# The flag read, its branch and the small products of an eight-core low-rank plus fp8 layer, put in another order

**Trace summary.** How to read it: one execution, slowest core, us unless ns; L and a number is a source line. 1 busy time by engine, 2 the same in 40 slices (tenths; PEclk the granted TensorE clock), 3 DMA queues, 4 the chain that set the end, 5 groups by cost and what they waited for, 6 DMA issues and landing times.

```text
span 237.3 us, 2584 instructions; the slowest of 8 cores (232.9 to 237.3 us)
## 1 busy us (share of the span) xinstructions
PE 217.6 (92%) x999; PEld 169.9 (72%) x999; DVE 140.5 (59%) x210; ACT 105.9 (45%) x101; POOL 25.4 (11%) x19
## 2 busy tenths in 40 slices
PE   0479999999989999999999999999999999897993
PEld 0347787788868888888878877878788788574442
DVE  0136535917673852876886998782255064389772
ACT  2546575378756338791590349030300120087610
POOL 0000000002124403232400000000001001006000
PEclk9999999999999999999999999999999999999999
DMA  4999970450699980724504220000000302149994
GB/s 66 317 294 331 343 265 7 162 185 10 185 255 310 294 354 21 256 98 177 180 0 177 90 86 3 0 0 0 0 3 0 88 1 42 68 133 303 208 282 142
DMA packets 10961, 34.03 MB, mean 143 GB/s; under 512 B 1600, under 2 KB 2112, under 8 KB 10944
## 3 DMA queue, kind: packets, MB, share of 16 engines
q1 hardware_dynamic: 9504, 30.48, 38.5%
q0 software_dynamic: 864, 3.21, 6.3%
q10 hardware_dynamic: 576, 0.11, 0.5%
HBM read 31.70 MB, written 2.10 MB: 142 GB/s over the span
## 4 chain that ended last, share of the span: by engine, by line
PE 72%; DVE 12%; DMA 8%; SPq 3%; issue 2%; ACT 1%; DVEq 0%
PE h_ps L442 40%; DMA w_land<-in_W 8%; PE h_ps L537 6%; PE h_ps L460 6%; PE h_ps L669 5%; PE side L427 4%; DVE sq_sum L912 2%; DVE tok_max L906 2%; DVE weight_q L1155 2%; PE h_ps L605 2%; SPq L314 1%; SPq L310 1%; DVE q L1143 1%; DVE weight_maxima L950 1%; DVE h_own L1141 1%
## 5 line engine op out<-in xcount | busy, mean ns | idle before, releaser
L442 PE MATMUL h_ps<-w_hi,x_hi 128*128 128x512 f32 x496 | 121.7, 396 | 11.9 <-ACT w_hi L730 9.3
L442 PEld LDWEIGHTS h_ps<-w_hi,x_hi 128*128 128x128 f32 x496 | 94.0, 191 | 33.5 <-issue 13.2
L906 DVE TENSOR_REDUCE tok_max<-h_ps 128x1 f32<-128x1024 f32 x29 | 35.4, 1223 | 32.9 <-PE h_ps L460 32.8
L707 ACT ACTIVATE sq<-x_land_odd 128x2048 bf16<-128x2048 f32 x8 | 15.2, 1904 | 18.0 <-DVE sq_sum L912 18.0
L707 ACT ACTIVATE sq<-x_land_even 128x2048 bf16<-128x2048 f32 x8 | 15.3, 1906 | 16.4 <-DVE sq_sum L912 16.4
L373 POOL TENSOR_TENSOR w_sq_sum<-w_sq_sum,w_sq 128x1152 bf16<-128x1152 bf16 x7 | 17.9, 2560 | 42.4 <-ACT w_sq L713 42.4
L700 ACT ACTIVATE x_hi<-x_land_even 128x1024 fp32r<-128x1024 f32 x15 | 15.4, 1055 | 15.6 <-DMA x_land_even<-in_x_t 12.9
L460 PE MATMUL h_ps<-b_hi,xa_hi 128*128 128x512 f32 x62 | 19.0, 395 | 0.9 <-DVE xa_hi L878 0.9
L700 ACT ACTIVATE x_hi<-x_land_odd 128x1024 fp32r<-128x1024 f32 x16 | 16.2, 1050 | 4.8 <-DMA x_land_odd<-in_x_t 4.8
L427 PE MATMUL side<-x_hi,a_hi 128*128 128x512 f32 x56 | 16.6, 401 | 0.0
L460 PEld LDWEIGHTS h_ps<-b_hi,xa_hi 128*128 128x128 f32 x62 | 11.4, 188 | 4.4 <-DVE xa_hi L878 2.2
(11 more groups left out here) (171 smaller groups left out, 218.2 us busy)
## 6 DMA issues: line engine op xcount, KB each, us to landing
x_land_odd<-in_x_t SPq DMA_DIRECT2D x16, 512.0 KB, 5.3
x_land_even<-in_x_t SPq DMA_DIRECT2D x15, 512.0 KB, 4.3
weight_f<-in_weight SPq DMA_DIRECT2D x8, 512.0 KB, 12.1
w_land<-in_W SPq DMA_DIRECT2D x7, 512.0 KB, 15.0
res<-in_bias SPq DMA_DIRECT2D x4, 512.0 KB, 6.6
res<-in_x_rows POOLq DMA_DIRECT2D x4, 512.0 KB, 8.4
out<-res SPq DMA_DIRECT2D x7, 256.0 KB, 2.9
x_land_even<-in_x_t SPq DMA_DIRECT2D x2, 256.0 KB, 7.2
```

The costliest lines, as they stand in the source:

```text
L442: nc.tensor.matmul(ps[:, hs], x_hi[:, c % 2, k, tok(j)], w_hi[:, k, hs], start=k == 0, stop=False)
L707: nc.scalar.activation(sq[:, :, :], x_land[c % 2][:, ks, :], ACT.Square).then_inc(squared, 1)
L906: nc.vector.tensor_reduce(tok_max[:, n:n + 1], h, AX.X, ALU.max, apply_absolute_value=True).then_inc(screened, 1)
```

**Starting point.**

| what | value |
|---|---|
| time, median of 3 runs | 238.31 us (238.0 to 239.61) |
| profiled execution: its time | 239.13 us |
| profiled execution: span of the slowest core (core 5) | 237.3 us |
| spans of the 8 cores | 232.9 to 237.3 us |
| granted TensorE clock, by core | 0.997 to 1.0 |
| TensorE busy, share of the span | 217.6 us, 92% |
| VectorE busy | 140.5 us, 59% |
| ScalarE busy | 105.9 us, 45% |
| chain of waits: TensorE's share | 72% |
| chain of waits: VectorE's share | 12% |

**Computes.**

```python
H = einsum('btd,od->bto', x, W)                     # x 32x128x1024, W 1024x1024
delta = (x A[idx]^T) Bm[idx]^T * scalings[idx]      # 8 adapters of rank 16
h = H + delta
amax_h, amax_w = max(abs(h)), max(abs(weight))      # over everything
x_scale = amax_h / 358.4
w_scale = maximum(amax_h, amax_w) / 358.4
q   = (h / x_scale).astype(float8_e4m3fn) * x_scale
w_q = (weight / w_scale).astype(float8_e4m3fn) * w_scale
out = x + einsum('bsd,od->bso', q, w_q) + bias
```

**Modification.**

- The correction products are cut at other places: 4 tiles instead of 2 stand ahead of the turn of the second value, none between it and the flag's read that stood there with 10, and 11 instead of 2 between the flag's read and the turn of the candidate's value. One tile instead of 2 stands ahead of the spread of the maximum. The number of tiles is the same.
- The 24 small products into `side` (`cand_ax_done`) move from before the first of these stretches to behind the turn of the second value. VectorE's multiply that reads them moves behind the flag.
- On TensorE all that follows the flag's read is written twice, in the body for flag 0, which comes first, and in the body for flag 1.
- VectorE reads the flag before it waits for the gathered row of W; the sum of the terms stands in either body, that for flag 1 first. It has a semaphore of its own, `terms_summed`.

```diff
-    9, 18, 28, 30, 32, 44, (PER_CHUNK - 1) * TILES_PER_SEQ)
+    9, 20, 20, 31, 32, 44, (PER_CHUNK - 1) * TILES_PER_SEQ)
@@ -608,37 +609,26 @@
                     pe.wait_ge(cand_xa_hi_ready, 1)
                 nc.tensor.matmul(cand_ps[:, first:end], cand_xa_hi[:, :], b_hi[:, first:end],
                                  start=False, stop=True).then_inc(cand_h_done, 1)
+            corr(TILES_PER_SEQ, SECOND_AT)
+            pe.wait_ge(cand_second_ready, 1)
+            pe.wait_ge(peaks_used, 1)
+            turn_column(cand_top8[:, 1:2], side[0:1, HALF:HALF + P], cand_second_turned)
             for k in range(KT):
                 nc.tensor.matmul(side[:, 0:ROWS], cand_hi[:, k, :], a_lo[:, k, :], start=k == 0, stop=False)
                 nc.tensor.matmul(side[:, 0:ROWS], cand_lo[:, k, :], a_hi[:, k, :], start=False, stop=False)
                 last = nc.tensor.matmul(side[:, 0:ROWS], cand_hi[:, k, :], a_hi[:, k, :], start=False, stop=k == KT - 1)
             last.then_inc(cand_ax_done, 1)
-            corr(TILES_PER_SEQ, SECOND_AT)
-            pe.wait_ge(cand_second_ready, 1)
-            pe.wait_ge(peaks_used, 1)
-            turn_column(cand_top8[:, 1:2], side[0:1, HALF:HALF + P], cand_second_turned)
             corr(SECOND_AT, PATH_AT)
 
-
-            pe.wait_ge(flag_ready, 1)
-            many = pe.value_load(flag[0:1, 0:1], min_val=0, max_val=1)
-            with pe.If(many == 1):
-
-                pe.wait_ge(cand_h_ready, len(CAND_PARTS))
-                for r in range(BATCH):
-                    exact(r)
-                pe.wait_ge(every_col_ready, 1)
-                turn_column(all_col[:, 0:1], side[0:1, HALF:HALF + P], every_col_turned)
-                pe.wait_ge(every_col_ready, 2)
-
-            corr(PATH_AT, VALUE_AT)
-            pe.wait_ge(cand_value_ready, 1)
-            turn_column(cand_value[:, 0:1], side[0:1, HALF + P:HALF + 2 * P], cand_value_turned)
-            corr(VALUE_AT, SPREAD_AT)
-            pe.wait_ge(amax_ready, 1)
-            nc.tensor.matmul(side[:, HALF + 2 * P:HALF + 2 * P + 2], ones[0:1, :], amax_row[0:1, :],
-                             start=True, stop=True).then_inc(amax_spread, 1)
-            corr(SPREAD_AT, FIRST_Q_AT)
+            def spread_amax():
+                corr(PATH_AT, VALUE_AT)
+                pe.wait_ge(cand_value_ready, 1)
+                turn_column(cand_value[:, 0:1], side[0:1, HALF + P:HALF + 2 * P], cand_value_turned)
+                corr(VALUE_AT, SPREAD_AT)
+                pe.wait_ge(amax_ready, 1)
+                nc.tensor.matmul(side[:, HALF + 2 * P:HALF + 2 * P + 2], ones[0:1, :], amax_row[0:1, :],
+                                 start=True, stop=True).then_inc(amax_spread, 1)
+                corr(SPREAD_AT, FIRST_Q_AT)
 
             def turn_q(j):
                 pe.wait_ge(quantised, j + 1)
@@ -681,14 +671,32 @@
             def wide_ready_at(k):
                 pe.wait_ge(wide_quantised, k + 1)
 
-            turn_q(0)
-            corr(FIRST_Q_AT, LAST_AT)
-            pe.wait_ge(wide_ready, 1)
-            is_wide = pe.value_load(wide[0:1, 0:1], min_val=0, max_val=1)
-            with pe.If(is_wide == 0):
-                products2(weight_q8, cast_ready)
-            with pe.If(is_wide == 1):
-                products2(weight_q, wide_ready_at)
+            def second_layer():
+                turn_q(0)
+                corr(FIRST_Q_AT, LAST_AT)
+                pe.wait_ge(wide_ready, 1)
+                is_wide = pe.value_load(wide[0:1, 0:1], min_val=0, max_val=1)
+                with pe.If(is_wide == 0):
+                    products2(weight_q8, cast_ready)
+                with pe.If(is_wide == 1):
+                    products2(weight_q, wide_ready_at)
+
+
+            pe.wait_ge(flag_ready, 1)
+            many = pe.value_load(flag[0:1, 0:1], min_val=0, max_val=1)
+            with pe.If(many == 0):
+                spread_amax()
+                second_layer()
+            with pe.If(many == 1):
+
+                pe.wait_ge(cand_h_ready, len(CAND_PARTS))
+                for r in range(BATCH):
+                    exact(r)
+                pe.wait_ge(every_col_ready, 1)
+                turn_column(all_col[:, 0:1], side[0:1, HALF:HALF + P], every_col_turned)
+                pe.wait_ge(every_col_ready, 2)
+                spread_amax()
+                second_layer()
 
         @blk.scalar
         def _(act):
@@ -1069,8 +1077,6 @@
             nc.vector.max(cand_top8[:, :], cand_tops[:, :]).then_inc(cand_second_ready, 1)
             dve.wait_ge(cand_second_ready, 1)
             nc.vector.max_index(cand_top8_at[:, :], cand_top8[:, :], cand_h[:, :]).then_inc(cand_at_ready, 1)
-            dve.wait_ge(cand_ax_done, 1)
-            then(nc.vector.tensor_tensor(cand_x[:, D:D + ROWS], side[:, 0:ROWS], cand_mask[:, :], ALU.mult))
 
 
             dve.wait_ge(cand_second_turned, 1)
@@ -1079,18 +1085,24 @@
                                            ALU.max, ALU.is_ge).then_inc(flag_ready, 1)
 
 
-            dve.wait_ge(cand_w_landed, 16)
-            for g in range(TERM_GROUPS):
-                part = slice(g * (D + ROWS) // TERM_GROUPS, (g + 1) * (D + ROWS) // TERM_GROUPS)
-                summed = nc.vector.scalar_tensor_tensor(cand_terms[:, part], cand_x[:, part], 1.0, cand_w[:, part],
-                                                        ALU.mult, ALU.mult, accum_out=cand_sums[:, g:g + 1])
-                if g == TERM_GROUPS - 1:
-                    then(summed)
-            nc.vector.tensor_reduce(cand_value[:, :], cand_sums[:, :], AX.X, ALU.add).then_inc(cand_value_ready, 1)
+            dve.wait_ge(cand_ax_done, 1)
+            then(nc.vector.tensor_tensor(cand_x[:, D:D + ROWS], side[:, 0:ROWS], cand_mask[:, :], ALU.mult))
+
+            def sum_terms():
+                dve.wait_ge(cand_w_landed, 16)
+                for g in range(TERM_GROUPS):
+                    part = slice(g * (D + ROWS) // TERM_GROUPS, (g + 1) * (D + ROWS) // TERM_GROUPS)
+                    summed = nc.vector.scalar_tensor_tensor(cand_terms[:, part], cand_x[:, part], 1.0, cand_w[:, part],
+                                                            ALU.mult, ALU.mult, accum_out=cand_sums[:, g:g + 1])
+                    if g == TERM_GROUPS - 1:
+                        summed.then_inc(terms_summed, 1)
+                dve.wait_ge(terms_summed, 1)
+                nc.vector.tensor_reduce(cand_value[:, :], cand_sums[:, :], AX.X, ALU.add).then_inc(cand_value_ready, 1)
 
             dve.wait_ge(flag_ready, 1)
             many = dve.value_load(flag[0:1, 0:1], min_val=0, max_val=1)
             with dve.If(many == 1):
+                sum_terms()
                 for r in range(BATCH):
                     low_rows(every_hi, r, h_ps[EVERY_TURN % HBUFS], every_lo)
                     dve.wait_ge(every_ax, r + 1)
@@ -1110,6 +1122,8 @@
                 nc.vector.tensor_reduce(every_peak[:, :], side[0:1, HALF:HALF + P], AX.X,
                                         ALU.max).then_inc(every_col_ready, 1)
                 dve.wait_ge(every_col_ready, 2)
+            with dve.If(many == 0):
+                sum_terms()
             dve.wait_ge(cand_value_turned, 1)
             then(nc.vector.tensor_reduce(cand_peak[:, :], side[0:1, HALF + P:HALF + 2 * P], AX.X, ALU.max,
                                          apply_absolute_value=True))
```

More of the change, by code:

```diff
@@ L252, in adaln_ffn @@
         sem("cand_h_done"), sem("cand_h_ready"), sem("cand_second_ready"), sem("cand_second_turned"))
+    terms_summed = sem("terms_summed")
     cand_at_ready, cand_w_landed, cand_value_ready, cand_value_turned = (
```

**Outcome.** Slower: a run takes 0.88% more time than it did.

The changed kernel took 240.43 us (median of 14 executions) against 238.36 us before, a ratio of 1.0088 with a 95% interval of 1.0065 to 1.0112. It is slower by 2.1 us, where 0.7 us less was forecast. Lines of the file have moved: L310 of before is L311, L359 is L360, L537 is L538, L549 is L550, L639 is L629, L648 is L638, L669 is L659.

A forecast was written before the change was run, and what follows sets the result against it. The way to the maximum (gathered row, sum, turn, spread, scales) bounds the end. A turn 0.2 us earlier (core 0: 0.1 later) and about 0.6 us less behind it gain 0.5 to 0.8, say 0.7: 237.6 us, range 236.4 to 238.8.

The forecast's parts named there:

- The strongest way to be slower: VectorE's jump or TensorE's doubled code fetches so long that sum or second layer starts 1 us or more late; 239.5 us.
- the sum itself: From the flag to the second layer: earlier turn plus one tile less behind it, 0.5 to 0.8 us gained.
- The gain is passed on: Second layer: TensorE later waits 1.44 us for VectorE's rows, which move with the scales, so the gain reaches the end.
- stood still for 1.04 us at the flag's branch: TensorE's pause jumping the unused body; falling through leaves 0.27 us, saving 0.77, or 0.46 on core 0.
- The turn comes 0.2 us earlier on the slowest core, 0.1 later on core 0: TensorE's turn of the second quantised sequence: pause saved, less one more tile of about 0.6 us ahead.
- say 0.7: Total gain up to the scales, from 0.5 to 0.8 us; one tile less behind the turn gives about 0.6.
- The moved small products and VectorE's earlier read cost nothing, as they fall under the gather.: Around the flag, while the gathered row of W is awaited: both moves put at no cost.

**Why the prediction was wrong.**

The forecast was 237.6 us, a gain of 0.7 us, by a shorter way from the candidate's value to the spread maximum; measured were 240.43 us against 238.36.

The main cause is the length of TensorE's program. Writing the rest of the work twice, for flag 0 and for flag 1, added 258 matmuls that never run. Of eight profiles the three with 4099 matmuls in the program start late and the five with 3841 or 3891 do not: the screening of the sequences, ahead of all that was edited, ended at 180.2 to 181.9 us instead of 178.6 to 179.2, with single issues of SyncE's first loads that took up to 4.2 us; its twelfth issue started at 8.9 to 10.0 us instead of 7.4 to 7.6 (means of the 8 cores). Adding 258 matmuls of dead code to the kernel before gave 240.47 us against 238.39 (ratio 1.0104, 1.0064 to 1.0144); taking as many dead ones out of the changed kernel gave 238.02 us (ratio 1.001, 0.9974 to 1.0047). The second cause is the end: TensorE's jump over the other body, of 5.2 us, moved from the flag to behind the last product, and the lag from VectorE's last row to the end of the span grew from 3.1 to 4.3 us (means of two profiles each). With the second layer written once behind both bodies, so that the jump no longer stood at the end, the lag was 2.55 us; with nothing written twice it was 3.33 us.

Point by point:

- "The strongest way to be slower" named the right thing, TensorE's code written twice, and looked for it in the wrong place. It expected late instructions at the sum or the second layer; from the scales' start to the last result of VectorE nothing changed (25.9 us before, 25.8 after), and on the slowest core VectorE was past its unused body 1.6 us before the gathered row was there. The step that failed is the sum itself, which ended with "The gain is passed on": it counted only what runs between the flag and the second layer, and had no term for the first loads and none for the way out of the body.
- TensorE "stood still for 1.04 us at the flag's branch", and the fall-through saves 0.46 to 0.77 us. The pause was a remainder. The branch itself took 4.2 us on that core (3.8 to 4.7 over the profiles of before), hidden under the matmuls already queued. With the tiles left behind the flag and the old jump put back ahead of them, nothing written twice, TensorE stood for 6.0 us on the slowest core and the kernel took 243.99 us. The fall-through is worth more than was said (its branch takes 0.09 us and leaves no pause), but the jump was not removed, only carried to the end. The prediction took the pause that showed for the price of the jump.
- With one tile more ahead of the turn of the value, "The turn comes 0.2 us earlier on the slowest core, 0.1 later on core 0"; with one tile less behind it, the scales gain 0.5 to 0.8 us, "say 0.7". Counted from the screening's end, the turn came 0.5 us earlier and the scales 0.9 us (means of the 8 cores, two profiles each), so the sum for this stretch was near. It was so partly by luck, as two of its terms were off in opposite ways. From the value's end to the start of the scales 3.1 us passed before and 1.5 after, 1.6 us less: TensorE now waits for the value, where it came late to it before. But the value itself came 0.7 us later, which the sum put at nothing.
- "The moved small products and VectorE's earlier read cost nothing, as they fall under the gather." The products do. But from the place's finding to the first sum 4.9 us passed before and 5.5 after, as the gather landed later: 5.3 to 5.7 us in the five profiles in which VectorE sets the flag first and reads the small products behind it, against 4.8 to 5.0 in the three of the old order, the one with the longer program among them. The flag is set 1.2 us earlier, counted from the place's finding, and with it the other engines' jumps come into the time of the gather. That these delay it is not shown; no run isolated it. The stretch up to VectorE's last result gained 1.0 us net.
- The range, 236.4 to 238.8 us, missed by the two terms that the sum did not have: 2.15 us at the start and 1.1 at the end, against 1.0 gained. The chance of 0.91 for a time within 1% of before came true (ratio 1.0088), but by the width of that class and not by the working, which had the sign wrong.

On jumps, the Trainium skill's page "Runtime: NRT & Kernel Launch", section "Instruction fetch mechanics", says that each engine streams its code in blocks of 16 KiB and that "branching breaks sequential prefetch": a taken branch out of the window has to wait for a load. The traces agree, with 0.09 us for the fall-through and 3.8 to 9.3 us for the jump; during the closing jump of the slowest core, 232.9 to 238.1 us, the instruction queue moved two packets of 16 KB. The same section says that a long kernel need not fit on the engine and that crossing a block is mostly hidden. For code that runs this case's traces show nothing against it; for code that does not run, the length cost 2.1 us here, and there the measurement decides.

What stays open: why the length of TensorE's program, or what goes with it in a longer program, holds up SyncE's first loads. No core of the eight profiles has a code load between the first issue and 30 us. Whether the price grows with the length or comes in a step between 3891 matmuls (screening's end 179.2 us) and 4099 was not tried. Nor was a kernel that keeps the gain in the edited stretch and has neither the long code nor a jump that shows, at the end or ahead of the quantised rows.

**What to carry to other kernels.**

A branch around a large body has three prices, and all must be in the sum: the jump, wherever the path that is taken has to make it; the queue that hides it, which must stay ahead of it; and the length of the program, even of code that never runs. Look up the branch's own row before pricing its pause: 1.04 us of idle time stood for a jump of 4.2 us. When a change moves the time against its own stretch, compare first the marks ahead of the edit and behind it; here that placed 2.15 us at a point that no edited line touches.

**What the runs showed of the hardware.**

- 258 matmuls in a body that never runs made the first loads late and the kernel slower by 2.1 us (240.47 against 238.39 us). That was not expected in any form.
- A taken jump of TensorE over the body for flag 1 took 3.8 to 4.7 us at the flag in the kernel before, behind 20 queued matmuls; 4.9 to 6.5 us at the same place behind the small products alone; 5.0 to 6.0 us at the changed kernel's end, and 5.1 to 5.9 us there with the body 258 matmuls shorter; 5.2 to 9.3 us ahead of the quantised rows, where the DMA engines were full (share 0.98 on the core with 9.3 us).
- After an idle stretch of 5 to 6 us the granted clock was 0.50, the 1.2 GHz level, and stayed there while TensorE worked again, from 216 to 220 us in one kernel and from 205 to 210 us in the other.
- SyncE's issue of a store, 0.33 us as a rule, took 2.70 us at its longest beside TensorE's closing jump on core 3 of the changed kernel (1.3 to 3.1 us over the cores), and at its longest 0.5 to 2.0 us over the cores of the kernels without that jump.
